# VectorE's bursts divided between score maxima, the second expert bias added in the slots, and ties by rank

## The edit

VectorE's work that stood in one burst behind the four maxima of a head is divided by a new function `between`, called after each single maximum: norms by tile, the choice of experts and the weights in four parts, the q/k parts one tile at a time, the sums behind the projection in three parts. Some of it moves to a later head: the front's norm from head 6 to 7, its transposes from 7 to 8, the routing to 8 and 9, the second norm from head 15 to head 0 of the next batch. `t_cwT`, `cwT_out`, `t_b2` and `b2_add` are gone. In each slot the bias row of the slot's expert is loaded across the partitions and added to the four result tiles, into a new tile `eb`, before the product with the weight and the gate. A tie among experts is resolved by multiplying the equality mask with a descending rank, taking the maximum and comparing: 12 steps a batch in place of 20.

```diff
-        NT_AT, GATE_AT, CW_AT, B2_AT = 2, 4, 7, 8
+        NT_AT, GATE_AT, TOP_AT, ROUTE_AT = 2, 4, 5, 8
+        QK_STEP = {(12, 0): 0, (12, 1): 1, (13, 0): 2, (14, 0): 3, (14, 1): 4}
...
                 sp.dma_start(xg[:, u], xs_d[bass.ds(row * SLOT, SLOT), XW:PW].rearrange("(t p) c -> p t c", p=128)).then_inc(ld_xg[u], 16)
+                sp.dma_start(b2b[:, u, :], b2[bass.ds(e, 1), :].rearrange("o c -> (o c)").partition_broadcast(128)).then_inc(ld_xg[u], 16)
...
-            def first_of(step, mask, eq):
-                step(v.tensor_copy(mask[:, :, 0:1], eq[:, :, 0:1]))
-                step(v.tensor_scalar(us[:, :, 0:1], eq[:, :, 0:1], -1.0, 1.0, ALU.mult, ALU.add))
-                for e in range(1, NE):
-                    step(v.tensor_tensor(mask[:, :, e:e + 1], eq[:, :, e:e + 1], us[:, :, 0:1], ALU.mult))
-                    if e + 1 < NE:
-                        step(v.tensor_tensor(us[:, :, 0:1], us[:, :, 0:1], mask[:, :, e:e + 1], ALU.subtract))
+            def best(i, at, kth, src, ties):
+                step, n = seq(i, NLG, at)
+                step(v.tensor_reduce(m12[:, kth, :], src[:], AX.X, ALU.max))
+                step(v.tensor_tensor(ties[:], src[:], bc(m12[:, kth, :].unsqueeze(2), [128, NT, NE]), ALU.is_equal))
+                step(v.tensor_tensor(ties[:], ties[:], rank[:], ALU.mult))
+            def first_of(i, at, ties, mask):
+                step, n = seq(i, NLG, at)
+                step(v.tensor_reduce(front[:], ties[:], AX.X, ALU.max))
+                step(v.tensor_tensor(mask[:], ties[:], bc(front[:].unsqueeze(2), [128, NT, NE]), ALU.is_equal))
+                return step
...
-            def b2_add(i):
-                for t in range(NT):
-                    v.wait_ge(S["b2_ps"], i * NT + t + 1)
-                    v.tensor_tensor(yt[:, t % 2, :], R[(t + 1) % 2][:, 0:C], gat[:, 1, :], ALU.mult).then_inc(S["b2g"], 1)
-                    v.wait_ge(S["b2g"], i * NT + t + 1)
-                    v.tensor_tensor(X2[:, i, t, :], X2[:, i, t, :], yt[:, t % 2, :], ALU.add).then_inc(S["x2_2"], 1)
+            def between(i, h, t, first, second, last):
+                routed = not (first or second)
+                if h == 0 and routed:
+                    norm_tail(i - 2, t)
+                if h == TOP_AT and routed:
+                    experts(i - 2, t)
+                if h == DELTA_AT + 1 and not last:
+                    xrot_stats(i + 1, t)
+                if h == NORM_AT and not last:
+                    norm_front(i + 1, t)
+                if h == ROUTE_AT and routed:
+                    weights(i - 2, t)
+                if h == ROUTE_AT + 1 and t == 0 and routed:
+                    places(i - 2)
+                if h == HLO_AT and t >= 2 and not last:
+                    h_lo(i + 1, t - 2)
+                if (h, t) in QK_STEP and not last:
+                    qk_parts(i + 1, (QK_STEP[h, t],))
+                if h in (13, 15) and not first:
+                    if t == 0:
+                        x2_gate(i - 1, (h - 13) // 2)
+                    if t == 1:
+                        x2_sum(i - 1, (h - 13) // 2)
+                    if t == 2:
+                        x2_stats(i - 1, (h - 13) // 2)

             def sequence(i, first=False, second=False, last=False):
                 for h in range(NH):
-                    maxima(i, h)
+                    for t in range(NT):
+                        maximum(i, h, t)
+                        between(i, h, t, first, second, last)
...
                 v.wait_ge(S["m2_ps"], s * HT + HT)
+                for m in range(NT):
+                    v.tensor_tensor(eb[:, m, :], m2_bank(m)[:, 0:C], b2b[:, u, :], ALU.add).then_inc(S["eb_in"], 1)
                 if not (isinstance(s, int) and s < 2):
                     v.wait_ge(S["sadd"], (s - 1) * (NT * 16))
                 for m in range(NT):
-                    v.scalar_tensor_tensor(et[:, u, m, :], m2_bank(m)[:, 0:C], cws[:, u, m:m + 1], xg[:, u, m, PG - XW:PC - XW],
+                    v.wait_ge(S["eb_in"], s * NT + (m + 1))
+                    v.scalar_tensor_tensor(et[:, u, m, :], eb[:, m, :], cws[:, u, m:m + 1], xg[:, u, m, PG - XW:PC - XW],
                                            ALU.mult, ALU.mult).then_inc(S["eg"], 1)
...
-            def t_cwT(i):
-                pe.wait_ge(S["cw_ready"], i * 7 + 7)
-                r = ring(0, S["cwT_sb"], i + 1)
-                for t in range(NT):
-                    last = pe.transpose(r[0:NE, t * 128:(t + 1) * 128], lg[:, t, :], ident[:])
-                last.then_inc(S["cwT_ps"], 1)
-            def t_b2(i):
-                pe.wait_ge(S["cwT_sb"], i + 1)
-                for t in range(NT):
-                    r = ring(t + 1, S["b2g"], i * NT + t + 1)
-                    mm(r[:, 0:C], zT[0:NE, t * 128:(t + 1) * 128], b2s[:], start=True, stop=True).then_inc(S["b2_ps"], 1)
...
                     if t == 0 and not first:
-                        pe.wait_ge(S["eg"], s * NT)
+                        pe.wait_ge(S["eb_in"], s * NT)
```

More of the change, by code:

```diff
@@ L116, in build @@
         ltri = sb("ltri", [128, 128])
+        rank = sb("rank", [128, NT, NE])
         back = sb("back", [128, NB, NT, NE])
@@ L242, in build @@
         GF = sb("GF", [128, 3, T])
+        eb = sb("eb", [128, NT, C])
         et = sb("et", [128, 2, NT, C])
+        b2b = sb("b2b", [128, 2, C])
         b1s = sb("b1s", [128, 2, HT])
@@ L751, in sequence @@
                         modulate(i - 2)
-                    if h == NORM_AT and not last:
+                    if h == DELTA_AT + 1 and not last:
                         eps_pow(i + 1, 0, S["mvf"], S["rstd_f"], S["var_eps"])
@@ L949, in gate_exp @@
                 act.activation(m12[:, 3, :], m12[:, 2, :], ACT.Exp).then_inc(S["g_exp"], 1)
-            def cwT_out(i):
-                act.wait_ge(S["cwT_ps"], i + 1)
-                act.activation(zT[0:NE, :], R[0][0:NE, :], ACT.Copy).then_inc(S["cwT_sb"], 1)
             def sequence(i, first=False, second=False, last=False):
                 for h in range(NH):
-                    if h == GATE_AT + 2 and not (first or second):
+                    if h == TOP_AT + 1 and not (first or second):
                         gate_exp(i - 2)
@@ L1187, in xrot, with xrot_stats, xrot_mean @@
                     v.tensor_tensor(X2[:, i, t, :], R[t % 2][:, 0:C], xin[:, t, :], ALU.add).then_inc(S["xrot"], 1)
-                for t in range(NT):
-                    wait_apart(v, S["xrot"], i * NT + t + 1)
-                    v.bn_stats(st6[:, 0, t, :], X2[:, i, t, :]).then_inc(S["bst"], 1)
+            def xrot_stats(i, t):
+                wait_apart(v, S["xrot"], i * NT + t + 1)
+                v.bn_stats(st6[:, 0, t, :], X2[:, i, t, :]).then_inc(S["bst"], 1)
+            def xrot_mean(i):
                 for t in range(NT):
@@ L1206, in norm_front, with normalise @@
[L1206 to L1216, removed]
+            def normalise(i, k, t, done):
+                v.tensor_scalar(xh[:, t, 0:256], X2[:, i, t, 0:256], mv[:, k, t, 0:1], rstd[:, k, t:t + 1],
+                                ALU.subtract, ALU.mult).then_inc(done, 1)
+                last = X2[:, i, t, 256:C]
+                v.tensor_scalar(xh[:, t, 256:XW].rearrange("p (r n) -> p r n", r=3),
+                                bc(last.unsqueeze(1), [128, 3, 32]), mv[:, k, t, 0:1], rstd[:, k, t:t + 1],
+                                ALU.subtract, ALU.mult).then_inc(done, 1)
@@ L1217, in h_lo, with norm_front @@
+            def norm_front(i, t):
+                if t == 0:
+                    if not fixed(i, 0):
+                        v.wait_ge(S["hT_ps"], i * 3)
+                        if not fixed(i, 1):
+                            v.wait_ge(S["nT_ps"], (i - 2) * 3)
+                            v.wait_ge(S["xm"], i - 2)
+                    v.wait_ge(S["rstd_f"], i + 1)
+                normalise(i, 0, t, S["xh_f1"])
+            def h_lo(i, c):
+                if c == 0 and not fixed(i, 0):
                     v.wait_ge(S["v_ps"], i * NT)
-                for c in range(2):
-                    v.wait_ge(S["hHi"], i * 4 + c + 1)
-                    v.tensor_tensor(Hl[:, c, :], F[:, c, :], Hh[:, c, :].bitcast(F32), ALU.subtract).then_inc(S["hLo"], 1)
+                v.wait_ge(S["hHi"], i * 4 + c + 1)
+                v.tensor_tensor(Hl[:, c, :], F[:, c, :], Hh[:, c, :].bitcast(F32), ALU.subtract).then_inc(S["hLo"], 1)
@@ L1237, in v_out, with maximum @@
                                     bv[:].rearrange("p (h d) -> p h d", h=NH), ALU.add).then_inc(S["v_sb"], 1)
-            def maxima(i, h):
+            def maximum(i, h, t):
                 q, s = h // 4, h % 4
-                for t in range(NT):
-                    v.wait_ge(S["s_ps"], i * 64 + (4 * h + t + 1))
-                    v.tensor_reduce(mx[:, q, s, t:t + 1], R[t % 2][:], AX.X, ALU.max, negate=True).then_inc(S["smax"], 1)
+                v.wait_ge(S["s_ps"], i * 64 + (4 * h + t + 1))
```

(160 more changed lines are left out.)

60 lines of the change are left out of this document (20 added, 40 removed).

## What the kernel has to compute

```python
x = x + ((z @ R) - z) @ U.T                        # z = x @ U, U = qr(P)
h = ln(x) * (1 + sc_msa) + sh_msa
q, k, v = split_heads(h @ w_qkv + b_qkv)
x = x + g_msa * (softmax(q @ k.T * 18**-0.5) @ v @ w_proj + b_proj)
xf = ln(x) * (1 + sc_mlp) + sh_mlp
top, which = top_k(xf @ w_gate, 2)                 # the lower index wins a tie
cw = sum(one_hot(which) * softmax(top))
eo = gelu(xf @ w1[e] + b1[e]) @ w2[e] + b2[e]      # for each expert e
x = x + g_mlp * sum_e(cw[e] * eo)
```

## The kernel as it stood

| what | value |
|---|---|
| time, median of three | 2128.41 us |
| the profiled execution, its own time / its span | 2131.62 us / 2129.6 us |
| busy over the span: PE, DVE, ACT, POOL | 86%, 49%, 34%, 25% |
| attention, 1030 to 1160 us: PE, DVE busy; granted clock | 111.06 us, 75.31 us; 0.89 |
| end of routing, 1390 to 1540 us: PE busy; granted clock | 83.94 us; 0.66 |
| slots, 1570 to 2115 us: PE, DVE busy; granted clock; DMA share | 544.33 us, 181.63 us; 1.00; 0.70 |

### Its profile

The page is one execution under the profiler, slowest core; times in us unless marked ns, Lnnn a source line. Parts: engine busy times, 40 slices in busy tenths (PEclk is TensorE's granted clock), DMA queues, the critical chain, the costliest instruction groups (busy, mean ns, idle before and its releaser), DMA issues. The chain is left out here.

```text
span 2129.6 us, 29802 instructions
## 1 busy us (share of the span) xinstructions
PE 1840.3 (86%) x8948; PEld 1150.5 (54%) x8948; DVE 1048.3 (49%) x2837; ACT 721.6 (34%) x1123; POOL 529.8 (25%) x610
## 2 busy tenths in 40 slices
PE   7979984889889888888898888986299999999997
PEld 3569742233434334333343343423189999999996
DVE  4577623656655656556655666533233333333332
ACT  1111111244433424334334234331044444444442
POOL 1150012221212503524225034043412212221122
PEclk9999997699989979989899799986599999999999
DMA  3530002333323522525225224123677768766772
GB/s 91 133 110 1 1 14 75 100 103 95 97 58 90 197 70 70 198 71 174 94 84 198 65 62 170 51 112 121 242 289 264 232 231 275 257 238 229 265 258 34
DMA packets 159456, 293.73 MB, mean 138 GB/s; under 512 B 31441, under 2 KB 135285, under 8 KB 152062
## 3 DMA queue, kind: packets, MB, share of 16 engines
q1 hardware_dynamic: 138182, 239.02, 34.1%
q0 software_dynamic: 21184, 53.69, 8.6%
HBM read 196.49 MB, written 95.77 MB: 137 GB/s over the span
## 5 line engine op out<-in xcount | busy, mean ns | idle before, releaser
L1243 DVE TENSOR_REDUCE mx<-ringR 128x1 f32<-128x512 f32 x512 | 336.5, 687 | 234.2 <-PE ringR L1731 215.8
L917 ACT ACTIVATE PT<-ringS 128x1024 f32<-128x1024 f32 x256 | 262.2, 1024 | 534.2 <-PE ringS L1742 534.2
L1756 PE MATMUL bankO<-PT,Va 128*32 128x512 f32 x1024 | 304.4, 677 | 21.1 <-ACT oTh L925 12.9
L1731 PE MATMUL ringR<-Ks,Qs 108*128 108x512 bf16 x512 | 216.1, 423 | 85.6 <-DVE mx L1243 61.5
L1489 DVE TENSOR_TENSOR Gl<-GF,Gh 128x512 fp32r<-128x512 f32 x171 | 118.3, 692 | 328.3 <-ACT Gh L1037 328.3
L1680 PE MATMUL ringS<-xn,wt 128*128 128x512 f32 x1026 | 265.7, 394 | 1.4 <-DVE xn L1480 1.4
L1731 PEld LDWEIGHTS ringR<-Ks,Qs 108*128 108x128 bf16 x512 | 50.8, 99 | 372.1 <-DVE mx L1243 173.7
L787 POOL DMA_INDIRECT out_y<-et,xg x76 | 123.1, 1620 | 475.6 <-DVE et L1504 458.3
L1032 ACT ACTIVATE GF<-ringS,b1s 128x512 f32<-128x512 f32 x171 | 117.8, 689 | 309.6 <-PE ringS L1682 307.6
L1680 PEld LDWEIGHTS ringS<-xn,wt 128*128 128x128 f32 x1026 | 186.6, 189 | 35.4 <-DVE xn L1480 1.8
L1742 PE MATMUL ringS<-Qs,Ks 111*128 111x512 bf16 x512 | 168.3, 413 | 0.0
(11 more groups left out here) (316 smaller groups left out, 3069.3 us busy)
## 6 DMA issues: line engine op xcount, KB each, us to landing
wt<-split_scratch SPq DMA_DIRECT2D x57, 1824.0 KB, 12.0
split_scratch<-rec SPq DMA_DIRECT2D x36, 608.0 KB, 5.1
Qs<-qk_scratch SPq DMA_DIRECT2D x192, 72.0 KB
xr<-slot_scratch SPq DMA_DIRECT2D x19, 704.0 KB, 5.7
qk_scratch<-prt SPq DMA_DIRECT2D x96, 126.0 KB
xg<-slot_scratch SPq DMA_DIRECT2D x19, 592.0 KB, 4.0
Ks<-qk_scratch SPq DMA_DIRECT2D x32, 216.0 KB
raw<-in_w SPq DMA_DIRECT2D x36, 144.0 KB, 2.7
```

Source lines behind the costliest of these rows:

```text
L917: act.activation(PT[:, h % 2, 2 * k:2 * k + 2, :], ST[k][:], ACT.Exp, scale=SCALE)\
L1243: v.tensor_reduce(mx[:, q, s, t:t + 1], R[t % 2][:], AX.X, ALU.max, negate=True).then_inc(S["smax"], 1)
L1731: mm(r[:], Qs[0:KROWS, h, t * 128:(t + 1) * 128], Ks[0:KROWS, h, :], start=True, stop=True)\
L1756: last = mm(OB[0][at:at + STRIP, :], Va[:, kt, h, :], PT[:, half, kt, :], start=(k == 0), stop=(k == 1))
```

## Timing with the edit

About level: a run takes 0.42% more time than it did.

The changed kernel takes 2135.16 us (median of 13 runs, 2131.68 to 2146.81) against 2128.41 us before (2119.97 to 2134.88 in 13 runs): a ratio of 1.0042 over all of these runs (the two medians alone give 1.0032), 95% interval 1.0024 to 1.006. The forecast was 2067 us. The two profiled executions lie closer together than the medians: the one of after took 2131.68 us, with a span of 2129.9 us, the one of before 2131.62 us, with 2129.6 us.

A forecast was written before the change was run, and what follows sets the result against it. TensorE was taken to set the pace through attention, its idling mostly scores waiting for VectorE to read their bank. The terms -29 - 31 - 3 + 2 = -61 us gave 2067 us, with a range of 2036 to 2102 us.

The forecast's parts named there:

- the gain of 31 us from dividing the bursts: Attention: with pieces of 0.4 to 1.3 us between maxima, half of TensorE's 61.5 us of score waits comes back, 31 us.
- The bias out of attention: Attention: transposed weights (0.84 us) and bias products (3.4 us) leave TensorE, 4.2 us a batch, about 29 us over seven batches.
- The scatters in the last batch: Last batch: bias additions gone from beside GpSimd's scatters, where an idle of 3.76 us stands; counted as 3 us gained.
- The slots: Slots: four additions of about 0.45 us before the products; only the last slot pays, 1.8 us, summed as 2 us lost.
- The strongest way to end slower: Every head: each piece delays the next maximum and score; 0.15 us on 512 maxima costs 77 us, about 2144 us; slower 0.06.

## Looking back

### Why the prediction was wrong

**The main cause.** Two things of some 50 us each cancel. With the second bias out of attention and the shorter tie rule, but VectorE's parts behind all four maxima at their old heads, the kernel takes 2080.32 us: a gain of 50 us. Dividing the parts and moving them to later heads brings it to 2135.16 us: a loss of 55 us, of which 34 us are the q/k parts alone (2101.61 us with them put back). Put into the kernel before by themselves, the same five pieces cost 32 us (2160.91 us).

**The step that failed** is the gain of 31 us from dividing the bursts. The prediction took half of the 61.5 us that TensorE waited for VectorE's maxima as coming back, and put the move of the parts to later heads at nothing. The runs show a loss of 55 us in its place. Most parts of the q/k burst had not held TensorE up: they stood where TensorE made its own q/k products and no score was to be read. In the trace before, VectorE idles 92.7 us in 36 waits for ScalarE to deliver those parts, while TensorE works. In the changed kernel that idle is 8.4 us, and the wait of VectorE for scores has grown from 215.8 to 296.2 us: the parts are done later, between maxima, where scores wait for them. TensorE's waits for maxima in attention rose from 81.9 to 94.6 us in place of falling by 31 us. Against the kernel with nothing divided and nothing moved, which makes the same matmuls, TensorE is idle for 34.6 us longer in attention (168.5 us, not 133.9 us) and busy for 15.5 us longer, with the clock at its lower level for 20.0 us more.

**Dividing came together with a move.** The q/k parts come from products at a head's end, and their pieces were put behind single maxima of the next head; other parts moved by a head as well. With the same parts at the same later heads but each head's parts in one burst the kernel took 2183.1 us. So postponing costs 103 us, and dividing at the later heads gives 48 us of it back. That gain is not the one that was forecast: TensorE's waits for maxima are 55.4 us with the bursts and 94.6 us with the pieces. Postponed in one burst, a q/k part holds up a chain of its own: GpSimd's third part, the store, ScalarE's emptying of the bank (99.0 us of waits for the store in that kernel, 22.3 us before) and with it TensorE, which waits 79.1 us for ScalarE's part. With the pieces that last wait is 11.7 us, before it was 14.9 us; there the loss stands in the waits for maxima and in slowed products. Over five batches, heads 12 to 15, 0 and 1 of the changed kernel are 34 us longer than before: TensorE idles 19 us more in them, and its clock is at the lower level for 26 us more. Dividing the parts at their old heads, where that is possible, was not tried.

**The bias out of attention, forecast at 29 us**: the mechanism was right, and the term was too small. It was sized by the duration of the work taken out, 4.2 us a batch. With only the bias and the tie rule changed in attention, the batch got 9.1 us shorter (141.2 to 132.1 us), and TensorE was busy for 42 us less from 357 us to the last maximum and idle for 8 us less. In head 9 of the sixth batch, where nothing was taken out, the same 46 matmuls take 8.84 us at a granted clock of 1.00 in place of 10.10 us at 0.88. Over five batches TensorE's clock is at its lower level, 1.2 GHz, for 95.6 us and not 134.2 us; at full speed the work of these 38.6 us takes up to 19 us less, an estimate of 4 us a batch. Of the 38.6 us, 31 us lie in heads 8 and 9, in and behind the bias products. In these two heads the clock is low for 31 and 34 us in the two kernels with the bias work and for 0 to 9 us in the six without it. All six have the shorter tie rule too, and what is due to it was not measured apart. It takes work off VectorE alone. In heads 5 and 6, ahead of which its steps stand, TensorE idles 3.3 us a batch in place of 4.6 us; beyond these 1.3 us it can have worked only through the clock.

The Trainium skill, in TensorE: Matmul & The Clock Gate, the part on the clock gate, says that the clock has these two levels and depends on how busy TensorE has been. On the levels the traces agree, with granted clocks of 0.5 and 1.00 only. On the second they are less plain: head 8 of the sixth batch before stands at 0.79 although TensorE is busy for 9.57 of its 10.20 us. The same page's part on the PE-mode transpose says that transposes do not count as busy in the same way. The traces do not decide whether that is the cause here: before, head 7 of the sixth batch holds 3.09 us of transposes and stands at a granted clock of 0.62, and head 8, with the bias products, at 0.79; without the bias work head 8 stands at 1.00, with the same transposes ahead of it. No run here takes the transposes away.

**The scatters in the last batch, forecast at 3 us**: the row was misread. The prediction put an idle of 3.76 us of GpSimd between two scatters down to the bias additions beside it. It is 3.75 us in the changed kernel, with no bias addition near it. The end of routing did get 2.7 us shorter (from the last maximum to the first transposed rows of the slots 139.0 us, before 141.7 us), but not in that gap; that the size came out is luck.

**The slots, forecast at 2 us** for the four additions of the last slot, which nothing hides: right in the mechanism. Behind TensorE's last product the end grew from 15.6 to 17.3 us. From the first transposed rows to that product it takes 583.8 us, before 582.4 us, which the forecast left out. Loading the bias row ahead of the weights changed nothing that the runs can tell (2136.53 us).

**The strongest way to end slower** was that each piece delays the next score a little, in every head, with a price of 77 us and 2144 us as the outcome. In its kind this came nearer than the forecast: pieces do delay scores. But it was not spread over 512 maxima. Heads 2 and 3, which got no pieces, are as long as before (7.2 and 7.5 us); the loss stands in heads 12 to 15, 0 and 1, while heads 5 to 9 got 6.4 us a batch shorter with the bias work gone. That 2135.16 us lies near 2144 us is luck, since the 50 us gained were priced at 29 us.

### What to carry to other kernels

A burst on an engine costs only what the pacing engine waits behind it. Before dividing one, look at what the pacing engine does while it runs. Here the q/k burst stood beside TensorE's own long insert, and its five parts, divided and put between the short steps of the next heads, cost 32 to 34 us. A part that fills a buffer has its own chain behind it, and moving it later moves the whole chain: all parts moved and not divided cost 103 us. And when two changes go in together, time each alone: here 50 us of gain lay hidden under 55 us of loss.

### What the runs showed of the hardware

A stretch of the same work comes at either clock, in the same execution. These are the windows of heads 5 and 6 of the fourth and the fifth batch in the kernel in which only the parts of heads 5 to 10 are divided (length, busy time and count of PE, PEld, DVE, ACT and POOL, then the granted clock, the DMA share and GB/s):

```profile
748.60:762.80 14.20, 13.15 (x55) 4.35 (x53) 11.01 (x35) 5.53 (x7) 0.03 (x1) 0.95 0.00 0
883.40:902.90 19.50, 18.46 (x53) 6.03 (x52) 11.09 (x35) 5.23 (x7) 0.05 (x1) 0.66 0.00 0
```

VectorE does the same 35 instructions in 11.0 and 11.1 us, and ScalarE the same 7; TensorE's counted matmuls are 55 and 53 of the same program. Two heads take 5.3 us longer at a granted clock of 0.66 in place of 0.95. Scores in them take 0.39 us and 0.61 us, by the timeline:

```profile
756.47 0.39 PE L1794 MATMUL ringR<-Ks,Qs 108*128 108x512 bf16 x1
...
893.87 0.61 PE L1794 MATMUL ringR<-Ks,Qs 108*128 108x512 bf16 x1
```

What set off the lower clock in the fifth batch and not in the fourth is not shown.

Work taken out can change the clock of work that it does not touch. With the bias out of attention (and the shorter tie rule), six batches' work of 4.2 us each, 25 us, was gone from TensorE up to the last maximum, and TensorE was busy there for 42 us less.
